# Another order of the side work around an attention loop, and a later fill of two tables

## The chip, the cores and the metric

One core of a Trainium2 chip runs the whole program in one launch. The metric is the device time of that execution in microseconds (us). The engines are PE (TensorE), ACT (ScalarE), DVE (VectorE), POOL (GpSimd) and SP (SyncE, which here issues transfers alone). Each engine works through its own list of instructions in order, and the lists meet only at semaphores.

## The reference

The input is x, 64 sequences of 128 tokens of width 512, and a context of the same shape. Cut to what matters:

```python
xn = layernorm(x)
q = rms_norm((xn @ Wq).reshape(B, S, 16, 128), qw)      # 16 heads
k = rms_norm((ctx @ Wk).reshape(B, S, 4, 128), kw)      # 4 key/value heads
v = (ctx @ Wv).reshape(B, S, 4, 128)
probs = softmax(q @ k.T / sqrt(128))                    # per head, k and v shared by 4 heads
x = x + (probs @ v).reshape(B, S, 2048) @ Wo
xn2 = layernorm(x)
# routing: 12 experts, the best two for each token, 854 places for each expert
probs = softmax(xn2 @ gate_w.T); rw, sel = top_k(probs, 2); rw = rw / rw.sum()
# each expert: silu((xs @ w1.T) * (xs @ w3.T)) @ w2.T on its tokens, weighted by rw
x = x + scatter_add(expert outputs)
```

## The kernel before, in words

The program has two stages. The first runs attention and routing over 64 blocks, a block being one sequence of 128 tokens; the second (`experts`) runs the 12 experts on gathered tokens. The change touches the first stage alone.

A block is cut into four steps, g = 0 to 3, called g0 to g3 below; one step is one key/value head with its four query heads. `body(b)` of each engine writes out the four steps by hand, and `loop` calls it for b = -1 to 2 unrolled, in a hardware loop for b = 3 to 61, and for b = 62 to 66 unrolled again. The order of the calls in `body` is the order of the instructions on that engine. Nothing reorders them, so an instruction that waits holds up all that stand behind it on its engine.

The work is a software pipeline. In step (b, g), `cur` is (b, g), `near` is two steps on, `far` three steps on, `before` one step back and `last` two steps back. In one step:

- PE computes `scores(cur)`, half of `keys(b+1)` or `values(b+1)`, `queries(far)`, in one step of four `route(b-2)` and in one `positions(b-2)`, then `out_project(last)` and `attend(before)`. Each product of full precision is made of three from high and low halves.
- DVE computes `maxima(cur)` (the row maxima of the scores, L1059 and L1062), `split_o(last)`, one side job, `normalise(cur)` (L1068, L1071), `widen_p(before)`, `split_p(cur)` (L1077), `split_q(near)` (four operations at L1050), and more side jobs of the block: `stats_x`, `sum_k` (L1024), `norm_k` (L1031), `choose` (from L1122), `count`, `residual` (L1093), `stats_2` (L1097), `norm2` (L1106) and `place` (L1147 to L1173).
- ACT computes `split_o(last)` (L927), side jobs, `exps(cur)` (four exponentials at L907), `widen_p(before)` (L921), `split_p(cur)` (L915), `split_q(near)` (four at L897) and `square_q(far)` (four at L888), with `split_x` (L862) behind that in g0 and `split_c` (L857) ahead of `split_p` in g3.
- POOL computes the low halves of x and the context (L1304, L1299), the reciprocal roots, and scatters the routing entries.
- SP issues the transposing transfers of q, p, k and xn2 (`turn_q` and so on), the loads and the stores.

The waits that matter are these. `exps(cur)` waits for `maxima(cur)`. ACT's `square_q(far)` waits for PE's `queries(far)`, and in g1 for `sum_k`. DVE's `split_p` waits for ACT's, DVE's `split_q` for ACT's (through `q_hi`). PE's `queries` waits for the `split_q` of the step before (through `q_lo`), since they share a bank; `out_project(last)` waits for DVE's `split_o(last)` (through `ot_lo`).

Ahead of the loop SP loads the weights in lots and then runs `fill_tables`, two transfers with no reader in the attention stage but the first scatter: the token table's empty entries, and 896 rows of 2 KB copied within device memory.

## Time and profile before

| | |
|---|---|
| device time, 3 runs | 2550.31, 2553.12, 2553.83 us; median 2553.12 |
| profiled execution | 2550.31 us, of which 2548.6 us from the first instruction to the last |
| share of the span busy | PE 94%, DVE 75%, ACT 71%, POOL 39% |
| granted clock of PE, mean | 0.966 |

The profile's rows give for each instruction its start and its length in us from the start of the span. The busy shares are means over a start of some 100 us, the attention loop up to about 2200 us, and the experts behind it. The length of a matmul overlaps with the next one's, so a PE that is always busy tells that it never waited, and no more.

### The profile page before, as it was taken

What the parts mean: (1) busy time and instruction counts of PE and PEld (TensorE: products, weight loads), DVE (VectorE), ACT (ScalarE), POOL (GpSimd) and SP (SyncE); (2) the same over time, 40 slices, a digit from 0 to 9 for tenths busy, and PEclk for the clock granted to TensorE, in tenths of its full rate; (3) what the DMA queues carried; (4) which work ended last, traced back from release to release, by engine and by line L of the source; (5) the groups of instructions that cost most, each with busy time, mean ns of one, the idle gap of its engine ahead of it and who ended that gap; (6) DMA issues with size and microseconds to landing.
All of it is one profiled execution on the core that took longest, in us unless ns stands there. A gap on an engine that the chain in (4) does not pass through costs nothing. (4 is left out here: it accounts for less than half of the span.)

```text
span 2548.6 us, 52734 instructions
## 1 busy us (share of the span) xinstructions
PE 2400.9 (94%) x12889; PEld 1872.0 (73%) x12889; DVE 1910.5 (75%) x5222; ACT 1811.8 (71%) x6581; POOL 992.4 (39%) x1279
## 2 busy tenths in 40 slices
PE   6999999999999999999999999999999999558885
PEld 4788888888888888888888888888888878435442
DVE  5778777787787877778778787777877878535554
ACT  4877777777777777777777777777777777424442
POOL 1233333333333333333333333333333333258885
PEclk9999999999999999999999999999999999868886
DMA  8465555555555555555555555555555555459997
GB/s 246 89 133 125 127 131 124 127 118 125 126 122 127 125 127 130 124 127 119 125 126 122 127 126 127 130 124 127 119 125 127 122 126 112 83 142 181 178 188 92
DMA packets 768403, 331.20 MB, mean 130 GB/s; under 512 B 694860, under 2 KB 695116, under 8 KB 768336
## 3 DMA queue, kind: packets, MB, share of 16 engines
q1 hardware_dynamic: 743152, 283.41, 50.0%
q0 software_dynamic: 22912, 43.16, 9.6%
q10 hardware_dynamic: 2304, 4.24, 0.5%
q8 instruction: 13, 0.21, 0.0%
q14 instruction: 22, 0.18, 0.0%
HBM read 108.15 MB, written 57.71 MB: 65 GB/s over the span
## 5 line engine op out<-in xcount | busy, mean ns | idle before, releaser
L907 ACT ACTIVATE work<-pb,small 128x128 f32<-128x128 f32 x1024 | 454.9, 454 | 215.6 <-DVE small L1062 215.6
L800 PE MATMUL pb<-wo_hi,ot_hi 128*128 128x512 f32 x1024 | 411.9, 402 | 7.9 <-DVE ot_lo L1004 7.9
L729 PE MATMUL pb<-wq_hi,x_hi 128*128 128x512 f32 x1024 | 399.6, 390 | 1.4 <-POOL x_lo L1304 1.4
L800 PE MATMUL pb<-wo_hi,ot_lo 128*128 128x512 f32 x1024 | 400.1, 391 | 0.0
L800 PE MATMUL pb<-wo_lo,ot_hi 128*128 128x512 f32 x1024 | 399.6, 390 | 0.0
L729 PE MATMUL pb<-wq_lo,x_hi 128*128 128x512 f32 x1024 | 399.4, 390 | 0.0
L729 PE MATMUL pb<-wq_hi,x_lo 128*128 128x512 f32 x1024 | 398.9, 390 | 0.0
L1050 DVE SCALAR_TENSOR_TENSOR work<-pb,small,work 128x128 f16<-128x128 f32 x1024 | 287.6, 343 | 51.5 <-ACT work L897 37.6
L888 ACT ACTIVATE pb<-pb 128x128 f32<-128x128 f32 x1024 | 289.3, 287 | 3.9 <-DVE small L1024 2.4
L897 ACT ACTIVATE work<-pb,small 128x128 f16<-128x128 f32 x1024 | 290.5, 365 | 1.3 <-DMA work<-work 0.8
L1077 DVE TENSOR_TENSOR work<-work 128x512 f16<-128x512 f32 x256 | 217.9, 851 | 93.8 <-ACT work L915 74.4
L1330 POOL TENSOR_TENSOR small<-small 128x4 f32<-128x4 f32 x256 | 273.3, 1067 | 29.5 <-POOL small L1327 18.7
L1304 POOL TENSOR_TENSOR x_lo<-work,x_hi 128x512 fp32r<-128x512 f32 x64 | 82.8, 1294 | 506.8 <-ACT x_hi L862 506.8
L927 ACT CAST ot_hi<-pb 128x512 fp32r<-128x512 f32 x256 | 150.6, 588 | 169.6 <-PE pb L788 169.4
L773 PEld LDWEIGHTS pb<-work 128*128 128x128 f16 x3072 | 172.8, 98 | 77.5 <-issue 77.5
L729 PEld LDWEIGHTS pb<-wq_hi,x_hi 128*128 128x128 f32 x1024 | 192.5, 188 | 47.1 <-POOL x_lo L1304 1.7
L773 PE MATMUL pb<-work 128*128 128x128 f16 x3072 | 216.6, 220 | 10.2 <-DMA work<-work 10.2
L800 PEld LDWEIGHTS pb<-wo_hi,ot_hi 128*128 128x128 f32 x1024 | 192.7, 188 | 45.2 <-DVE ot_lo L1004 10.0
L915 ACT CAST work<-work 128x512 f16<-128x512 f32 x256 | 158.5, 619 | 94.5 <-DVE work L1071 94.5
L729 PE MATMUL pb<-wkv_hi,c_hi 128*128 128x512 f32 x512 | 224.5, 438 | 0.0
L800 PEld LDWEIGHTS pb<-wo_hi,ot_lo 128*128 128x128 f32 x1024 | 193.0, 188 | 41.4
L729 PEld LDWEIGHTS pb<-wq_hi,x_lo 128*128 128x128 f32 x1024 | 192.4, 188 | 40.5
(144 smaller groups left out, 5224.9 us busy)
## 6 DMA issues: line engine op xcount, KB each, us to landing
work<-x SPq DMA_DIRECT2D x128, 256.0 KB
work<-cT SPq DMA_DIRECT2D x64, 256.0 KB, 2.8
work<-xT SPq DMA_DIRECT2D x64, 256.0 KB
out<-work SPq DMA_DIRECT2D x64, 256.0 KB, 2.2
xn_scratch<-work SPq DMA_DIRECT2D x64, 256.0 KB, 2.1
work<-work SPq DMA_TRANSPOSE x640, 3.1
wq_raw<-wq SPq DMA_DIRECT2D x4, 1024.0 KB, 14.4
wo_raw<-wo ACTq DMA_DIRECT2D x4, 1024.0 KB, 7.0
```

Source lines behind the costliest of these rows:

```text
L729: mm = nc.tensor.matmul(bank[:, :], lhs[a][:, c, :], rhs[b_][:, c, :], start=(c == 0 and n == 0), stop=(c == NC - 1 and n == 2))
L773: mm = nc.tensor.matmul(S_B[:, h * 128:(h + 1) * 128], qT16[:, 4 * a + h, :], kT16[:, 4 * b_ + g, :], start=(n == 0), stop=(n == 2))
L800: mm = nc.tensor.matmul(WO_B[:, :], otp[a][:, h, :], wop[b_][:, g * HPG + h, :], start=(g == 0 and h == 0 and n == 0), stop=(g == NG - 1 a ...
L888: sq = nc.scalar.activation(SQ_B[:, cols], Q_BS[g % 2][:, cols], ACT.Square, scale=1.0 / QS, accum_out=q_ssq[:, h:h + 1])
L897: hi = nc.scalar.activation(q16[:, h, :], Q_BS[g % 2][:, h * 128:(h + 1) * 128], ACT.Copy, scale=q_rms[g % 2][:, h:h + 1])
L907: ex = nc.scalar.activation(probs[:, cols], S_B[:, cols], ACT.Exp, bias=nmax[:, h:h + 1], scale=esc, accum_out=psums[:, h:h + 1])
L915: nc.scalar.copy(p16[:, HI, :], probs.rearrange("p (h t) -> p h t", h=HPG)).then_inc(p_hi, 1)
L927: nc.scalar.copy(otp[0][:, :, :], heads(OT_B)).then_inc(ot_hi, 1)
L1050: lo = nc.vector.scalar_tensor_tensor(out=q16[:, 4 + h, :], in0=Q_BS[g % 2][:, h * 128:(h + 1) * 128], scalar=q_rms[g % 2][:, h:h + 1], in ...
L1077: nc.vector.tensor_tensor(p16[:, LO, :], probs.rearrange("p (h t) -> p h t", h=HPG), p16[:, HI, :], ALU.subtract).then_inc(p_lo, 1)
L1304: nc.gpsimd.tensor_tensor(xp[1][:, :, :], raw_x.rearrange(by_chunk, c=NC), xp[0][:, :, :].bitcast(f32), ALU.subtract).then_inc(x_lo, 1)
L1330: nc.gpsimd.tensor_tensor(q_rms[g % 2], q_ms, neghalf, ALU.pow).then_inc(q_r, 1)
```

## The change

The change keeps every computation and moves calls within the lists of the five engines:

- ACT: `square_q(far)`, and `split_x` behind it in g0, go from behind `split_q` to ahead of `split_p`; `split_c` (g3) now stands behind `square_q`. `exp_diff` goes from g2 to the end of g3.
- DVE: `sum_k` goes from g2, ahead of `normalise`, to the end of g1. `norm2` goes from the end of g3 to ahead of `normalise` in g3. `copy_logits`, `count` and `choose` go one step later, and the first two to ahead of `split_p`. `place(b-2)` at the end of g3 becomes `place(b-3)` at the end of g0.
- PE: `route` and `positions` go one step later, with their waits.
- POOL: `rms_k` goes from g2 to g1, `scatter` from g0 to g1.
- SP: `turn_xn2` goes behind `turn_p` in g0, `store_xn2` ahead of it in g3. `fill_tables` goes from ahead of the loop into step g1 of block 1. The lots are renumbered, so that the first lot of Wq is split ahead of Wv's; they are loaded in the same order as before.

```diff
--- before.py
+++ after.py
@@ -554,10 +554,10 @@
             block = ctx.enter_context(nc.Block())
 
 
-            LOTS = [("k", 0), ("v", 0), ("q", 0), ("q", 1), ("q", 2), ("q", 3)] + [("o", n) for n in range(NG)]
+            LOTS = [("k", 0), ("q", 0), ("v", 0), ("q", 1), ("q", 2), ("q", 3)] + [("o", n) for n in range(NG)]
             SPLIT_FIRST = {(-1, 1): (1, 2, 3), (-1, 2): (4,), (-1, 3): (5,)}
             SPLIT_LAST = {(0, 1): (6,), (0, 2): (7,), (0, 3): (8,), (1, 0): (9,)}
-            MEANS = {(-1, 0): (2,), (-1, 1): (3,), (-1, 2): (4,), (-1, 3): (5,)}
+            MEANS = {(-1, 0): (1,), (-1, 1): (3,), (-1, 2): (4,), (-1, 3): (5,)}
 
             def lots(table, b, g):
 
@@ -670,11 +670,10 @@
                 sp.dma_start(wb[:, :], qw.broadcast_to([128, HD])).then_inc(d_small, 16)
                 sp.dma_start(work[:, 6, 0:HD], kw.broadcast_to([128, HD])).then_inc(d_small, 16)
                 load_stat(0)
-                for l in (2, 1, 3, 4, 5):
+                for l in range(1, 6):
                     load_lot(l)
                 sp.dma_start(gate[:, :, :], gateT).then_inc(d_gate, 16)
                 sp.wait_ge(s_const, 1)
-                fill_tables()
 
                 def body(b):
                     for g in range(NG):
@@ -685,8 +684,6 @@
                             turn_q(*nxt)
                         if g == 0 and live(b + 2):
                             load_c(b + 2)
-                        if g == 0 and live(b - 2):
-                            turn_xn2(b - 2)
                         if g == 1 and live(b - 1):
                             load_res(b - 1)
                         if g == 1 and live(b + 2):
@@ -696,10 +693,14 @@
                             store_x1(b - 1)
                         if g == 3 and live(b + 1):
                             turn_k(b + 1)
+                        if g == 3 and live(b - 1):
+                            store_xn2(b - 1)
                         if live(b):
                             turn_p(*cur)
-                        if g == 3 and live(b - 1):
-                            store_xn2(b - 1)
+                        if g == 0 and live(b - 2):
+                            turn_xn2(b - 2)
+                        if g == 1 and isinstance(b, int) and b == 1:
+                            fill_tables()
 
                 loop(sp, body)
                 sp.wait_ge(d_x1, 16 * NB)
@@ -778,8 +779,9 @@
                     u = 4 * b + g
                     if g == 0:
                         wait(pe, v_lo, b + 1)
+                    if g == 1:
                         wait(pe, lg_cp, b - 1)
-                    if g == 1:
+                    if g == 2:
                         wait(pe, pm, b - 1)
                     wait(pe, pt_hi, u + 1)
                     wait(pe, pt_lo, u + 1)
@@ -804,7 +806,7 @@
 
                 def route(b):
                     wait(pe, d_xT, 16 * (b + 1))
-                    wait(pe, ot_lo, min(4 * b + 8, NU) if isinstance(b, int) else 4 * b + 8)
+                    wait(pe, ot_lo, min(4 * b + 9, NU) if isinstance(b, int) else 4 * b + 9)
                     for c in range(NC):
                         nc.tensor.matmul(OT_B[:, 0:3 * E], xT16[:, c, :], gate3[:, c, :], start=(c == 0), stop=False)
                         mm = nc.tensor.matmul(OT_B[:, 0:2 * E], xT16[:, NC + c, :], gate3[:, c, 0:2 * E],
@@ -814,7 +816,7 @@
                 def positions(b):
                     wait(pe, mk, b + 1)
                     wait(pe, mac, b + 1)
-                    wait(pe, ot_lo, min(4 * b + 9, NU) if isinstance(b, int) else 4 * b + 9)
+                    wait(pe, ot_lo, min(4 * b + 10, NU) if isinstance(b, int) else 4 * b + 10)
                     nc.tensor.matmul(OT_B[:, 0:2 * E], tri[:, :], mask, start=True, stop=False)
                     nc.tensor.matmul(OT_B[:, 0:2 * E], ones_b[:, :], macc[:, :],
                                      start=False, stop=True).then_inc(pos_done, 1)
@@ -835,9 +837,9 @@
                             values(b + 1, g - 2)
                         if live(far[0]):
                             queries(*far)
-                        if g == 1 and live(b - 2):
+                        if g == 2 and live(b - 2):
                             route(b - 2)
-                        if g == 2 and live(b - 2):
+                        if g == 3 and live(b - 2):
                             positions(b - 2)
                         if live(last[0]):
                             out_project(*last)
@@ -971,26 +973,26 @@
                             split_xn2(b - 2)
                         if g == 1 and live(b):
                             split_v(b)
-                        if g == 2 and live(b - 2):
-                            exp_diff(b - 2)
                         if g == 3 and live(b + 1):
                             split_k(b + 1)
                         if live(b):
                             exps(*cur)
                         if live(before[0]):
                             widen_p(*before)
+                        if live(far[0]):
+                            square_q(*far)
+                        if g == 0 and live(b + 1):
+                            split_x(b + 1)
                         if g == 3 and live(b + 2):
                             split_c(b + 2)
                         if live(b):
                             split_p(*cur)
                         if live(near[0]):
                             split_q(*near)
-                        if live(far[0]):
-                            square_q(*far)
-                        if g == 0 and live(b + 1):
-                            split_x(b + 1)
                         if g == 1 and live(b + 1):
                             square_k(b + 1)
+                        if g == 3 and live(b - 2):
+                            exp_diff(b - 2)
                         for l in lots(SPLIT_LAST, b, g):
                             head_of_lot(l)
 
@@ -1240,34 +1242,34 @@
                             split_xn2(b - 2)
                         if g == 1 and live(b):
                             split_v(b)
-                        if g == 2 and live(b + 1):
-                            sum_k(b + 1)
                         if g == 3 and live(b + 1):
                             split_k(b + 1)
+                        if g == 3 and live(b - 1):
+                            norm2(b - 1)
                         if live(b):
                             normalise(*cur)
                         if live(before[0]):
                             widen_p(*before)
+                        if g == 2 and live(b - 2):
+                            copy_logits(b - 2)
+                        if g == 3 and live(b - 2):
+                            count(b - 2)
                         if live(b):
                             split_p(*cur)
-                        if g == 1 and live(b - 2):
-                            copy_logits(b - 2)
-                        if g == 2 and live(b - 2):
-                            count(b - 2)
                         if live(near[0]):
                             split_q(*near)
                         if g == 0 and live(b + 1):
                             stats_x(b + 1)
-                        if g == 1 and live(b - 2):
-                            choose(b - 2)
+                        if g == 0 and live(b - 3):
+                            place(b - 3)
+                        if g == 1 and live(b + 1):
+                            sum_k(b + 1)
                         if g == 2 and live(b + 1):
                             norm_k(b + 1)
+                        if g == 2 and live(b - 2):
+                            choose(b - 2)
                         if g == 2 and live(b - 1):
                             stats_2(b - 1)
-                        if g == 3 and live(b - 1):
-                            norm2(b - 1)
-                        if g == 3 and live(b - 2):
-                            place(b - 2)
                         for l in lots(SPLIT_LAST, b, g):
                             rest_of_lot(l)
 
@@ -1353,16 +1355,16 @@
                             split_x(b + 1)
                         if g == 3 and live(b + 2):
                             split_c(b + 2)
-                        if g == 2 and live(b + 1):
-                            rms_k(b + 1)
                         if live(far[0]):
                             rms_q(*far)
                         if g == 0 and live(b + 1):
                             eps_of_x(b + 1)
-                        if g == 0 and isinstance(b, int) and b == 2:
+                        if g == 1 and isinstance(b, int) and b == 2:
                             pool.wait_ge(d_sent, 32)
-                        if g == 0 and live(b - 3):
+                        if g == 1 and live(b - 3):
                             scatter(b - 3)
+                        if g == 1 and live(b + 1):
+                            rms_k(b + 1)
                         if g == 2 and live(b - 1):
                             rstd2(b - 1)
```

## Rows read from the trace of the kernel before

**Rows 1.** The page: busy us of each engine, share of the span, instructions.

```profile
PE 2400.9 (94%) x12889; PEld 1872.0 (73%) x12889; DVE 1910.5 (75%) x5222; ACT 1811.8 (71%) x6581; POOL 992.4 (39%) x1279
```

**Rows 2.** Stretches: length, busy us of each engine, granted clock, DMA share, GB/s.

```profile
50.00:100.00 50.00, 41.62 (x196) 32.24 (x197) 33.46 (x77) 35.15 (x127) 8.76 (x13) 0.85 0.42 92
...
600.00:900.00 300.00, 300.00 (x1704) 242.34 (x1703) 239.47 (x701) 232.68 (x884) 107.38 (x153) 1.00 0.56 125
```

**Rows 3.** DVE in order of time through one block: start, length, [idle before <- releaser].

```profile
1006.30 0.68 DVE L1016 BATCH_NORM_STATS2 small<-work 128x6 f32<-128x512 f32 x1
...
1007.28 0.69 DVE L1059 TENSOR_REDUCE small<-pb 128x4 f32<-128x512 f32 x1
...
1013.85 0.17 DVE L1122 MAX8 small<-small 128x8 f32<-128x12 f32 x1
...
1014.79 0.69 DVE L1093 TENSOR_TENSOR work<-work,pb 128x512 f32<-128x512 f32 x1
1015.89 0.69 DVE L1059 TENSOR_REDUCE small<-pb 128x4 f32<-128x512 f32 x1 [0.41 <-PE pb L773]
...
1017.36 0.68 DVE L1024 TENSOR_REDUCE small<-pb 128x4 f32<-128x512 f32 x1
1018.78 0.18 DVE L1068 RECIPROCAL small<-small 128x4 f32<-128x4 f32 x1 [0.74 <-ACT work L907]
...
1021.41 1.13 DVE L1050 SCALAR_TENSOR_TENSOR work<-pb,small,work 128x128 f16<-128x128 f32 x4 [0.18 <-ACT work L897]
1022.46 1.12 DVE L1031 SCALAR_TENSOR_TENSOR work<-pb,small,wqk_rows 128x128 f32<-128x128 f32 x4
1023.49 0.69 DVE L1097 BATCH_NORM_STATS2 small<-work 128x6 f32<-128x512 f32 x1
...
1024.36 0.69 DVE L1059 TENSOR_REDUCE small<-pb 128x4 f32<-128x512 f32 x1
...
1031.15 0.53 DVE L1106 TENSOR_SCALAR work<-work,small 128x512 f32<-128x512 f32 x1
1031.60 0.14 DVE L1147 TENSOR_SCALAR small<-small 128x1 f32<-128x1 f32 x1
...
1033.17 0.69 DVE L1059 TENSOR_REDUCE small<-pb 128x4 f32<-128x512 f32 x1 [0.41 <-issue]
...
1040.81 0.69 DVE L1059 TENSOR_REDUCE small<-pb 128x4 f32<-128x512 f32 x1
```

**Rows 4.** ACT in order of time, parts of g2 and of g0.

```profile
1016.88 0.46 ACT L907 ACTIVATE work<-pb,small 128x128 f32<-128x128 f32 x1 [0.99 <-DVE small L1062]
...
1018.63 0.62 ACT L921 CAST pt_hi<-work 128x512 fp32r<-128x512 f16 x1
1019.72 0.62 ACT L915 CAST work<-work 128x512 f16<-128x512 f32 x1 [0.47 <-DVE work L1071]
...
1038.62 0.29 ACT L888 ACTIVATE pb<-pb 128x128 f32<-128x128 f32 x1
...
1039.75 0.62 ACT L862 CAST x_hi<-work 128x512 fp32r<-128x512 f32 x1
1040.26 0.60 ACT L927 CAST ot_hi<-pb 128x512 fp32r<-128x512 f32 x1
```

**Rows 5.** POOL and DVE in order of time, where they meet in g3.

```profile
1028.33 1.31 POOL L1299 TENSOR_TENSOR c_lo<-work,c_hi 128x512 fp32r<-128x512 f32 x1 [2.75 <-ACT c_hi L857]
...
1028.85 1.35 DVE L1077 TENSOR_TENSOR work<-work 128x512 f16<-128x512 f32 x1 [0.35 <-ACT work L915]
```

**Rows 6.** The first 100 us: PE's longest wait in the loop (us, times, longest).

```profile
PE pb L773 <- DMA work<-work: 10.2, 1, 10.2
```

**Rows 7.** SP's issue of the copy, and DMA issues with median us to landing.

```profile
15.99 6.65 SPq L664 DMA_DIRECT2D out<-x x1
...
work<-work SPq DMA_TRANSPOSE x640, 3.1
...
out<-x SPq DMA_DIRECT2D x1, 1792.0 KB, 17.2
```

## The prediction

> **What bounds the kernel now.** I read the page's engine line first, then the kernel in stretches, then the loop instruction by instruction. The reader should see in the page that PE is busy 94% of the span [rows 1], and in the stretches that this mean hides two regimes. In the loop PE is busy 300.00 of 300 us at granted clock 1.00; in the first 100 us it is not [rows 2]. The chain of waits that ended last lies wholly in the experts, which the change leaves alone, so it tells nothing here. So in the loop PE sets the pace. Nothing that the change does to ACT, DVE, POOL or SP can make the loop faster, since PE's own work stays the same. The question is only whether the others still keep up.
>
> A block takes 33.53 us: the same DVE operation, `maxima` of g1, starts at 1007.28 and again at 1040.81 [rows 3]. I call the start of `maxima` in step g the point Mg. In the block shown M1 is 1007.28, M2 1015.89, M3 1024.36, M0 1033.17 and the next M1 1040.81, so the steps from one to the next are 8.61, 8.47, 8.81 and 7.64 us. What stands ahead of each Mg tells who was late. M2 has 0.41 us of idle DVE ahead of it, released by PE. M0 has 0.41 us put down to "issue", at the place of the loop's jump. M1 and M3 have none: there PE had already handed over the scores, and DVE came straight from other work [rows 3]. So DVE, 80% busy in the loop (239.47 of 300) [rows 2], is behind by a little in half of the steps, and its chain has only 0.41 us per block in hand that PE releases. This is the number on which the case turns.
>
> That chain goes through ACT. From M2: the exponentials start 0.99 later (1016.88), `widen_p` 2.74 later (1018.63), ACT's `split_p` 3.83 later (1019.72) [rows 4], DVE's `split_q` 5.52 later (1021.41) and it ends, by the next start, 6.57 later (1022.46) [rows 3]. Behind that come DVE's side jobs of the step, and then the next M. Busy shares don't show it, because it alternates between two engines, each of which is idle while the other works.
>
> **The change, part by part.** I add up the new chain from M to M, from these starts.
>
> *`square_q` ahead of `split_p`.* Before, ACT had 0.47 us idle between `widen_p` and `split_p` [rows 4]. Four squares take 1.13 us from start to next start (1038.62 to 1039.75) [rows 4]. They no longer lie behind `split_q`, where DVE did not wait for them, but ahead of it. `widen_p` takes 0.51 (an estimate from the other cast of this size, 1039.75 to 1040.26 [rows 4]). So `split_p` starts at M + 2.74 + 0.51 + 1.13 = M + 4.38. From there to DVE's `split_q` it is 1.69 as before (1019.72 to 1021.41), and 1.05 for it. It ends at M + 7.12 in place of M + 6.57. Queued behind it are `split_q`, and behind that DVE's tail and the next `maxima`. The squares' own wait for PE's `queries` should end before ACT comes to them once the chain is late; while it is not, that wait would only add to the chain.
>
> *g0.* `split_x` now also lies ahead of `split_p`: 0.51. It releases POOL's x_lo 0.5 us ahead of DVE's `split_p`. The trace shows what this does where c_lo does the same in g3: DVE's L1077 takes 1.35 us, not 0.69, while POOL's c_lo runs 1.31 us [rows 5]. Part of it is covered; g3's `split_q` ends at M3 + 6.79 (1031.15) against M2 + 6.57, so I price the meeting at 0.22, bounds 0 and 0.66. Behind `split_q` stand `stats_x`, 0.98 (1006.30 to 1007.28), and now `place`, which took 1.57 less the idle 0.41 = 1.16 (1031.60 to 1033.17) [rows 3]. Sum: 7.12 + 0.51 + 0.22 + 0.98 + 1.16 = 9.99.
>
> The Trainium skill, "SBUF — State Buffer", section "SBUF: two separate sides", speaks against this edit: GpSimd and a VectorE operation with two SBUF inputs take one exclusive pair of ports, and the second comes to a full stop until the first ends. By it x_lo would hold L1077 up in g0 as c_lo does in g3; without it the sum would be 0.22 a block less.
>
> *g1.* `sum_k` comes out of the idle 0.74 ahead of `normalise` [rows 3], which hid it, and goes to the tail, ahead of g2's `residual`. Each has a length of 0.68 or 0.69 [rows 3]; back to back such operations start 0.61 apart (an estimate, from four operations of 1.13 whose successor starts after 1.05: the overlap is 0.08). Sum: 7.12 + 0.61 + 0.61 = 8.34. PE's squares of k (ACT) end ahead of DVE's `split_q`, so they add nothing.
>
> *g2.* The tail is `norm_k` 1.03 (1022.46 to 1023.49), `stats_2` 0.87 (to 1024.36), and new here `choose`, 0.94 (1013.85 to 1014.79) [rows 3]. `copy_logits` falls into the time in which DVE waits for the later `split_p`: nothing; 0.2 if that cover is gone. Sum: 7.12 + 1.03 + 0.94 + 0.87 = 9.96.
>
> *g3.* Before, `split_q` ended at M3 + 6.79, c_lo included. The squares come on top, 1.13. `place` is gone, `norm2` (0.53) fits into the idle 0.74 ahead of `normalise`, and `count` hides as `copy_logits` does. The jump's 0.41 stays. Sum: 6.79 + 1.13 + 0.41 = 8.33.
>
> All four: 9.99 + 8.34 + 9.96 + 8.33 = **36.62 us a block** against 33.53, which PE sets. So the chain through ACT and DVE takes over as the bound, and a block costs **3.09 us** more. PE gets the same 3.09 us of idle time, ahead of `out_project` (it waits for `split_o`, which follows M) and ahead of `queries` (it waits for `q_lo`). PE's own work is 33.53 / 4 = 8.38 us a step, so it falls behind DVE in none by more than 0.05 and gains 1.6 in g0 and g2. Bounds: without either meeting of POOL and DVE's surplus (0.22) and with the side jobs overlapping better (0.3) 2.6; with the full 0.66, covers gone and 0.2 of semaphore time, 3.7.
>
> *The rest.* Blocks 3 to 62 have all parts of the chain: 60 x 3.09 = 185. Blocks 0 to 2 lack `place` and partly `choose`, and their chain was already the bound for some steps, so they take the additions nearly in full: 5 (bounds 2 and 9). At the start, `sum_k` moves out from behind the weights' scaling and lets `norm_k` start 0.7 earlier; PE's stall of 10.2 us at the first scores [rows 6] shrinks by that, -1 (bounds -10 and 0, the stall itself). PE's `route` and `positions` and POOL's edits keep their length and lie in slack. The last blocks drain with `place` one step later: 1.
>
> `fill_tables` blocks SP for 6.65 us at the copy, and the copy landed 17.2 us after issue, where a transpose lands in 3.1 [rows 7]. In the loop it stands ahead of `turn_q`, for the scores of the step after the next call. I take 3 once; bounds 0 (all within the chain's slack) and 14 (17.2 less 3.1). The Trainium skill, "DMA: Bandwidth & Descriptors", section "Queues, rings and completion order", has descriptors consumed in ring order on each DMA engine, so a transpose issued after the copy could not overtake it; by that the upper bound would be the likelier, 11 us more.
>
> Total on the profiled execution: 2550.3 + 185 + 5 - 1 + 1 + 3 = 2743. The median of the runs lies 2.8 above the profiled one, so **2746 us**, 7.6% slower.
>
> **The rivals.** *PE stays the bound.* ACT is busy 232.68 of 300 us [rows 2], DVE 80%, no work is added, and moving `square_q` to where ACT was idle reads like a gain. If the added pieces did fall into idle time, the loop would keep its 33.53. The time would be 2553 from the loop, less up to 10.2 [rows 6] from a start without the fill's traffic, plus up to 14 for the fill: 2543 to 2567. It decides if the new chain is at or under 33.53, that is if my sum is 3.09 too high; the 0.41 of slack by itself would have to be eight times what it is. Against it: each edit to the order is on the chain by its own row. Chance 0.07, of which 0.04 on the faster side.
>
> *A part is covered.* If ACT's squares were to overlap with DVE's waits so that only the moved DVE jobs count, or the jobs and not the squares, the addition is about half, 1 to 2.4 a block: 2615 to 2700. Chance 0.08.
>
> *PE's clock falls too.* In the stretch from 50 to 100 us, with idle gaps, the granted clock is 0.85 and PE is busy 41.62 of 50 [rows 2]; in the loop, with no gap, it is 1.00. The new gaps, at most 9.99 - 8.38 = 1.6 us in one step, could bring the lower level back each block. PE has 3.09 us a block to absorb that. A fall of 0.15 over a block of 33.5 us of work costs 0.15 / 0.85 x 33.5 = 5.9, so 2.8 more than it has: 2746 + 60 x 2.8 = 2914. Against it: the gaps are spread and short. Chance 0.06.
>
> **How the numbers follow.** The forecast has 0.79. Its own bounds are 2550 + 60 x 2.6 + 2 - 10 = 2698 and 2550 + 60 x 3.7 + 9 + 1 + 14 = 2796, with the 2.8 of the median about 2701 and 2799. Those ends need all small terms on one side, so 2700 to 2800 holds nearly all of the forecast's weight and a touch of the neighbours: a little under 8 in 10. I leave out the other three cases, which lie wide apart. About 0.2% (5 us) is what a measurement of this kernel can tell from no change. Faster by more has 0.04, within it 0.03, slower 0.93.
>
> **What the changed kernel's profile would show.** Right: PE busy some 91 to 92% of a loop stretch, with waits on `ot_lo` (L1004 of before) and on `q_lo` (L1050 of before); `maxima` 36 to 37 us apart from block to block, with steps near 10.0, 8.3, 10.0 and 8.3; no wait of `maxima` for PE's scores; DVE's `split_p` in g0 at 1.35 us. The step on the squares is right if ACT goes from `widen_p` to the squares and from them to `split_p` with no idle time. The fill shows as one gap of PE in block 1. Wrong: PE at 300 of 300, or `maxima` released by PE or by a transfer, or a granted clock under 1 in the loop. A miss of a dependency, above all a new one that ties `square_q` to a PE which is itself late, would make the block longer than 36.6; an ACT that starts `exps` earlier relative to `maxima` would make it shorter.

## The result and the profile after

The changed kernel takes 2714.69 us (median of 4 runs, 2709.59 to 2715.43) against 2553.3 us for the kernel before. The ratio is 1.063, 95% interval 1.0612 to 1.0648: slower, as forecast, and inside the range, 31 us below the predicted 2746. The profiled execution took 2715.45 us, its span 2713.7 us.

First the page's engine line and the kernel in stretches, to be held against [rows 1] and [rows 2] (length, busy us of PE, PEld, DVE, ACT, POOL, granted clock, DMA share, GB/s).

```profile
PE 2468.4 (91%) x12889; PEld 1854.0 (68%) x12889; DVE 1932.4 (71%) x5222; ACT 1776.6 (65%) x6581; POOL 1032.3 (38%) x1279
```

```profile
50.00:100.00 50.00, 37.75 (x188) 28.81 (x189) 30.62 (x70) 31.61 (x114) 10.19 (x13) 0.90 0.43 90
100.00:150.00 50.00, 41.15 (x213) 32.13 (x212) 31.68 (x72) 32.46 (x121) 13.57 (x18) 0.93 0.56 120
...
600.00:900.00 300.00, 288.48 (x1576) 222.21 (x1576) 226.26 (x646) 214.29 (x836) 103.95 (x141) 1.00 0.53 116
```

The number of instructions is the same, and in the loop every engine does less in 300 us than before: PE 1576 matmuls for 1704. The instruction counts show the loss better than PE's busy time, which fell by 4% only, since the lengths of matmuls overlap and cover part of each gap. The clock of this stretch stays at 1.00. At 0.93 for 100 to 150 us it does not; that is the stall in block 1, taken up with the fill below.

The waits of PE, its weight loads (PEld), DVE and ACT from 300 to 2100 us, 50 blocks (us, times, longest):

```profile
PE pb L820 <- DVE ot_lo L1006: 47.0, 50, 1.2
PEld pb L802 <- DVE ot_lo L1006: 27.2, 50, 0.6
PEld pb L730 <- DVE work L1052: 30.7, 103, 0.5
PE pb L730 <- POOL c_lo L1301: 11.9, 50, 0.3
```

```profile
ACT work L909 <- DVE small L1064: 429.6, 200, 3.3
DVE work L1079 <- ACT work L917: 219.2, 200, 1.5
DVE small L1070 <- ACT work L909: 156.2, 200, 1.3
DVE work L1052 <- ACT work L899: 36.3, 100, 1.0
```

Every wait of DVE in the loop is now on ACT, and ACT's exponentials (L909) wait for DVE's maxima in every step. No `maxima` waits for PE any more, in no step of 50 blocks; PE waits for DVE instead, most at `positions` (L820), and its weight loads also at `out_project` (L802) and `queries` (L730). So a chain between two engines has taken over. Here it is through one block, DVE in order of time (L1061 is `maxima`, L1059 of [rows 3]; L1079 `split_p`, L1052 `split_q`):

```profile
1003.34 0.68 DVE L1061 TENSOR_REDUCE small<-pb 128x4 f32<-128x512 f32 x1
...
1008.88 1.36 DVE L1079 TENSOR_TENSOR work<-work 128x512 f16<-128x512 f32 x1 [1.42 <-ACT work L917]
1010.17 1.11 DVE L1052 SCALAR_TENSOR_TENSOR work<-pb,small,work 128x128 f16<-128x128 f32 x4
1011.21 0.68 DVE L1018 BATCH_NORM_STATS2 small<-work 128x6 f32<-128x512 f32 x1
...
1013.26 0.69 DVE L1061 TENSOR_REDUCE small<-pb 128x4 f32<-128x512 f32 x1
...
1020.37 0.68 DVE L1026 TENSOR_REDUCE small<-pb 128x4 f32<-128x512 f32 x1
...
1021.56 0.69 DVE L1061 TENSOR_REDUCE small<-pb 128x4 f32<-128x512 f32 x1
...
1028.67 1.12 DVE L1033 SCALAR_TENSOR_TENSOR work<-pb,small,wqk_rows 128x128 f32<-128x128 f32 x4
...
1031.44 0.69 DVE L1061 TENSOR_REDUCE small<-pb 128x4 f32<-128x512 f32 x1
...
1038.26 1.11 DVE L1052 SCALAR_TENSOR_TENSOR work<-pb,small,work 128x128 f16<-128x128 f32 x4
1039.29 0.68 DVE L1061 TENSOR_REDUCE small<-pb 128x4 f32<-128x512 f32 x1
```

Mg is, as in the prediction, the start of `maxima` in step g: M0 is 1003.34, M1 1013.26, M2 1021.56, M3 1031.44 and the next M0 1039.29. `split_q` ends 7.87 us after M0, 7.11 after M1 and M2 (forecast 7.12) and 7.85 after M3. And ACT in g0, from `widen_p` through the squares, `split_x` and `split_p` (against [rows 4]):

```profile
1006.07 0.62 ACT L923 CAST pt_hi<-work 128x512 fp32r<-128x512 f16 x1
1006.60 0.26 ACT L890 ACTIVATE pb<-pb 128x128 f32<-128x128 f32 x1
...
1007.72 0.61 ACT L864 CAST x_hi<-work 128x512 fp32r<-128x512 f32 x1
1008.23 0.63 ACT L917 CAST work<-work 128x512 f16<-128x512 f32 x1
```

There is no idle time between them: squares 1.12 us, `split_x` 0.51, both wholly ahead of `split_p`.

Over blocks 3 to 62 (the first M0 of block 3 at 176.12, of block 63 at 2334.76) a block takes 2158.64 / 60 = 35.98 us; before it was 33.53 by the same count.

### The profile page after: what moved, and what is told of

The parts are those of the page before. It is cut to its first block and busy times, and to the rows that moved or that the text cites. A ratio compares the mean times of both kernels' runs of the same rounds, so it can differ in the third digit from the quotient of the medians.

```text
span 2713.7 us, 52797 instructions
## 1 busy us (share of the span) xinstructions
PE 2468.4 (91%) x12889; PEld 1854.0 (68%) x12889; DVE 1932.4 (71%) x5222; ACT 1776.6 (65%) x6581; POOL 1032.3 (38%) x1279
## 5 line engine op out<-in xcount | busy, mean ns | idle before, releaser
L909 ACT ACTIVATE work<-pb,small 128x128 f32<-128x128 f32 x1024 | 455.1, 455 | 552.7 <-DVE small L1064 552.7
L1079 DVE TENSOR_TENSOR work<-work 128x512 f16<-128x512 f32 x256 | 259.7, 1015 | 281.0 <-ACT work L917 281.0
L802 PE MATMUL pb<-wo_hi,ot_hi 128*128 128x512 f32 x1024 | 418.0, 408 | 18.0 <-DVE ot_lo L1006 10.7
L730 PE MATMUL pb<-wq_hi,x_hi 128*128 128x512 f32 x1024 | 410.9, 401 | 5.2 <-DVE work L1052 5.1
L802 PE MATMUL pb<-wo_hi,ot_lo 128*128 128x512 f32 x1024 | 400.7, 391 | 0.0
L730 PE MATMUL pb<-wq_lo,x_hi 128*128 128x512 f32 x1024 | 400.0, 391 | 0.0
L802 PE MATMUL pb<-wo_lo,ot_hi 128*128 128x512 f32 x1024 | 400.0, 391 | 0.0
L730 PE MATMUL pb<-wq_hi,x_lo 128*128 128x512 f32 x1024 | 399.6, 390 | 0.0
L1052 DVE SCALAR_TENSOR_TENSOR work<-pb,small,work 128x128 f16<-128x128 f32 x1024 | 286.8, 340 | 54.7 <-ACT work L899 54.6
L1329 POOL TENSOR_TENSOR small<-small 128x4 f32<-128x4 f32 x256 | 107.5, 420 | 551.9 <-ACT pb L890 551.9
L890 ACT ACTIVATE pb<-pb 128x128 f32<-128x128 f32 x1024 | 280.5, 274 | 2.7 <-PE pb L730 2.7
L1332 POOL TENSOR_TENSOR small<-small 128x4 f32<-128x4 f32 x256 | 257.9, 1008 | 29.6 <-POOL small L1329 18.9
L730 PEld LDWEIGHTS pb<-wq_hi,x_hi 128*128 128x128 f32 x1024 | 192.2, 188 | 81.4 <-DVE work L1052 38.9
L802 PEld LDWEIGHTS pb<-wo_hi,ot_hi 128*128 128x128 f32 x1024 | 192.3, 188 | 79.7 <-DVE ot_lo L1006 45.9
L730 PE MATMUL pb<-wkv_hi,c_hi 128*128 128x512 f32 x512 | 226.9, 443 | 14.0 <-POOL c_lo L1301 14.0
L802 PEld LDWEIGHTS pb<-wo_hi,ot_lo 128*128 128x128 f32 x1024 | 192.5, 188 | 41.9
L730 PEld LDWEIGHTS pb<-wq_hi,x_lo 128*128 128x128 f32 x1024 | 192.2, 188 | 41.7
L730 PEld LDWEIGHTS pb<-wq_lo,x_hi 128*128 128x128 f32 x1024 | 192.4, 188 | 36.9
L802 PEld LDWEIGHTS pb<-wo_lo,ot_hi 128*128 128x128 f32 x1024 | 192.9, 188 | 34.0
```

Of the source, the lines that this page charges most:

```text
L730: mm = nc.tensor.matmul(bank[:, :], lhs[a][:, c, :], rhs[b_][:, c, :], start=(c == 0 and n == 0), stop=(c == NC - 1 and n == 2))
L802: mm = nc.tensor.matmul(WO_B[:, :], otp[a][:, h, :], wop[b_][:, g * HPG + h, :], start=(g == 0 and h == 0 and n == 0), stop=(g == NG - 1 a ...
L890: sq = nc.scalar.activation(SQ_B[:, cols], Q_BS[g % 2][:, cols], ACT.Square, scale=1.0 / QS, accum_out=q_ssq[:, h:h + 1])
L909: ex = nc.scalar.activation(probs[:, cols], S_B[:, cols], ACT.Exp, bias=nmax[:, h:h + 1], scale=esc, accum_out=psums[:, h:h + 1])
L1052: lo = nc.vector.scalar_tensor_tensor(out=q16[:, 4 + h, :], in0=Q_BS[g % 2][:, h * 128:(h + 1) * 128], scalar=q_rms[g % 2][:, h:h + 1], in ...
L1079: nc.vector.tensor_tensor(p16[:, LO, :], probs.rearrange("p (h t) -> p h t", h=HPG), p16[:, HI, :], ALU.subtract).then_inc(p_lo, 1)
```

## The experiments

Ratios are to the kernel before, run on the same chip as each experiment, which took 2546 to 2549 us there. "Block" is the mean distance of `maxima` of g0 over some 57 blocks of the loop.

**ACT's order alone.** The kernel before, with this edit in ACT's body and no other:

```diff
                         if live(before[0]):
                             widen_p(*before)
+                        if live(far[0]):
+                            square_q(*far)
+                        if g == 0 and live(b + 1):
+                            split_x(b + 1)
                         if g == 3 and live(b + 2):
                             split_c(b + 2)
                         if live(b):
                             split_p(*cur)
                         if live(near[0]):
                             split_q(*near)
-                        if live(far[0]):
-                            square_q(*far)
-                        if g == 0 and live(b + 1):
-                            split_x(b + 1)
```

> The kernel before, with one edit: ACT's square_q(far) and split_x stand ahead of split_p, split_c behind square_q, as in the changed kernel; DVE, PE, POOL and SP keep the order of before. Theory (the chain from maxima to maxima through ACT and DVE is the bound, and the squares are most of it): split_q ends 7.87, 7.11, 7.11 and 7.85 us behind maxima in g0 to g3, as in the changed kernel, and before's tails stand behind it (0.87; 0.94 + 0.61; 1.03 + 0.88; 0.45 + 1.16 + 0.41), so a block takes 36.2 us and the kernel some 2553 + 60 x 2.7 + 5 = 2720 us, as slow as the whole change or slower. Rival (the moved DVE jobs are what costs, the squares fall into ACT's idle time): 2553 to 2560. Rival (half and half): about 2630.

Measured: 2728.63 us, ratio 1.0713 (1.069 to 1.0736), a block 36.37 us (36.2 expected), steps 8.8, 8.65, 9.0 and 9.9. Two `maxima` of g0, one block apart:

```profile
1155.03 0.69 DVE L1059 TENSOR_REDUCE small<-pb 128x4 f32<-128x512 f32 x1 [0.41 <-issue]
...
1191.39 0.69 DVE L1059 TENSOR_REDUCE small<-pb 128x4 f32<-128x512 f32 x1 [0.41 <-issue]
```

So this one edit is enough, and it costs more alone than within the whole change. The other edits take 0.4 us a block back from it: `norm2` is hidden (0.45) and the loop's jump is free (0.41, below), against 0.6 for `sum_k` and some smaller terms.

**All but ACT's order.** The changed kernel with the same lines put back, here the gist of it:

```diff
-                        if live(far[0]):
-                            square_q(*far)
...
                         if live(near[0]):
                             split_q(*near)
+                        if live(far[0]):
+                            square_q(*far)
```

> The changed kernel with ACT's old order: square_q, split_x and split_c back where they stood before (exp_diff stays at the end of g3, since choose moved); all other edits stay. Theory: the chain is 6.57 to 6.79 us up to split_q's end in each step, plus the new tails, together 26.5 + 6.1 = 32.6 us a block, under PE's 33.53, so PE sets the pace again and the time is 2553 us plus 5 to 9 for the fill and the first blocks: 2558 to 2562. Rival (sum_k and choose in the tails cost about 1.5 a block by themselves): 2640.

Measured: 2582.73 us, ratio 1.0145 (1.0123 to 1.0167), a block 33.99 us. Three quarters of the loss are gone; but the expectation of "no cost" missed by 0.45 us a block. Its DVE rows show two things that the sum of 32.6 did not have:

```profile
1023.96 0.70 DVE L1158 TENSOR_SCALAR small<-small 128x2 f32<-128x2 f32 x1
...
1025.33 0.69 DVE L1061 TENSOR_REDUCE small<-pb 128x4 f32<-128x512 f32 x1
...
1032.67 0.69 DVE L1026 TENSOR_REDUCE small<-pb 128x4 f32<-128x512 f32 x1 [0.67 <-ACT pb L875]
```

A small operation of `place` in g0 takes 0.70 us, not 0.15, while POOL computes x_lo. And with ACT's old order the squares of k come late in g1, so that `sum_k` in its new place waits 0.67 us for them. The two make 0.55 + 0.67 = 1.2 us, which brings 32.6 to 33.8; the last 0.2 I have not placed. No idle time released by PE is left on DVE: the chain is the bound here too, by a little.

**The same with `sum_k` back as well.** `sum_k` (DVE) and `rms_k` (POOL) return to g2, as in the diff of the next experiment, and ACT's order is as in the one before:

> The changed kernel with two edits undone: ACT's order as before, and sum_k and rms_k back in g2. Theory: with ACT's order alone undone a block took 33.99 us with no idle time released by PE in the loop, and DVE waited 0.67 us in g1 for ACT's squares of k ahead of sum_k; without sum_k there (0.67 + 0.60) the chain is 32.7 us, under PE's 33.53, and PE sets the pace again: ratio 1.003 to 1.006, of which 0.003 is the fill. Rival (place and choose in their new steps cost by themselves): the block stays at 33.9 us, ratio 1.013.

Measured: 2555.33 us, ratio 1.0023 (1.0013 to 1.0033), a block 33.51 us. PE sets the pace again, as DVE's list of waits over 300 to 2100 us says:

```profile
DVE small L1061 <- PE pb L774: 37.7, 53, 0.7
```

`maxima` waits for the scores once a block. So `place`, `choose`, `route` and the others in their new steps cost nothing by themselves: they lie in a chain that has room for them. What is left of the ratio is the fill, below.

**`sum_k` back, the squares left ahead.** The changed kernel with the two lines of g1 back in g2 (DVE's edit; POOL's `rms_k` likewise):

```diff
+                        if g == 2 and live(b + 1):
+                            sum_k(b + 1)
                         if g == 3 and live(b + 1):
                             split_k(b + 1)
...
-                        if g == 1 and live(b + 1):
-                            sum_k(b + 1)
```

> The changed kernel with sum_k (DVE) and rms_k (POOL) back in g2, sum_k ahead of normalise; the rest as changed. Theory: sum_k takes 0.60 us out of the tail of g1 and falls into the 1.34 us in which DVE waits for the exponentials in g2, where it costs nothing; a block takes 35.97 - 0.60 = 35.37 us, the kernel 2714 - 36 = 2678, ratio 1.049 to the one before. Rival (PE or POOL hold the steps too, since norm_k waits for POOL's root): the time stays within 10 us of 2714.

Measured: 2678.41 us, ratio 1.051 (1.0491 to 1.0529), a block 35.43 us, the step of g1 7.7 in place of 8.3. So the 0.6 us are on the chain in g1 and free in g2.

**`split_x` back.** The changed kernel with one cast of ACT moved back:

```diff
                         if live(far[0]):
                             square_q(*far)
-                        if g == 0 and live(b + 1):
-                            split_x(b + 1)
...
                         if live(near[0]):
                             split_q(*near)
+                        if g == 0 and live(b + 1):
+                            split_x(b + 1)
```

> The changed kernel with only ACT's split_x (g0) back behind split_q; square_q stays ahead of split_p. Theory: the 0.51 us of the cast leave the chain and with them the meeting of POOL's x_lo and DVE's split_p (1.36 us for it against 0.69, of which 0.24 are on the chain), so a block takes 35.95 - 0.75 = 35.2 us and the kernel 2714 - 45 = 2669. Rival (the meeting costs nothing on the chain): 35.44 us a block, 2684. Rival (the two engines don't meet on a port, DVE's operation is longer for another reason): its length stays at 1.36 us and the time is 2684.

Measured: 2662.52 us, ratio 1.0451 (1.0428 to 1.0474), a block 35.23 us. In g0 DVE's `split_p` is back at its short length, and POOL's x_lo now runs behind it:

```profile
1023.27 0.69 DVE L1079 TENSOR_TENSOR work<-work 128x512 f16<-128x512 f32 x1 [0.90 <-ACT work L917]
```

```profile
1024.86 1.28 POOL L1306 TENSOR_TENSOR x_lo<-work,x_hi 128x512 fp32r<-128x512 f32 x1 [6.42 <-ACT x_hi L864]
```

A block is 0.75 us shorter. The cast itself is 0.51 of that, which leaves 0.24 for the meeting. In the changed kernel POOL's x_lo stood here:

```profile
1008.41 1.29 POOL L1306 TENSOR_TENSOR x_lo<-work,x_hi 128x512 fp32r<-128x512 f32 x1 [4.88 <-ACT x_hi L864]
```

It ran to 1009.70. DVE's `split_p` of the same block (1008.88 to 1010.24, above) ended 0.54 us behind it, somewhat less than the 0.69 that the operation takes alone. So DVE stood still until POOL was nearly or wholly through. The Trainium skill, "SBUF — State Buffer", section "SBUF: two separate sides", says that of two such operations the one that starts first keeps the shared ports to its end while the other is blocked, and the trace agrees with it.

**`place` back at the loop's jump.** The changed kernel with `place(b - 2)` at the end of g3 in place of `place(b - 3)` at the end of g0:

```diff
-                        if g == 0 and live(b - 3):
-                            place(b - 3)
...
                         if g == 2 and live(b - 1):
                             stats_2(b - 1)
+                        if g == 3 and live(b - 2):
+                            place(b - 2)
```

> The changed kernel with DVE's place back at the end of g3 (for block b-2), just ahead of the loop's jump; the rest as changed. Theory (the 0.41 us put down to issue ahead of maxima of g0 in the kernel before comes from DVE's sequencer having no long operation to run ahead of: eleven short ones, each with a wait, stand ahead of the jump; where four long ones stand there, as in the changed kernel, the jump is free): the jump's 0.4 comes back, a block takes 36.35 us, the kernel 2714 + 59 x 0.41 = 2738. Rival (the jump costs nothing in a chain that is bound by ACT and DVE, wherever place stands): 35.95 us a block and 2714, no change.

Measured: 2745.73 us, ratio 1.0784 (1.0762 to 1.0807), a block 36.55 us, so 0.57 more than with the change as it is; 0.41 were expected. The idle time is back in the rows, ahead of `maxima` of g0:

```profile
1016.70 0.14 DVE L1149 TENSOR_SCALAR small<-small 128x1 f32<-128x1 f32 x1
...
1017.69 0.16 DVE L1175 TENSOR_TENSOR small<-small 128x2 int32<-128x2 f32 x1
1018.27 0.69 DVE L1061 TENSOR_REDUCE small<-pb 128x4 f32<-128x512 f32 x1 [0.42 <-issue]
```

The last operation ends at 1017.85, the next starts at 1018.27. In the changed kernel, where four operations of `split_q` stand ahead of the same jump, it starts 1.03 us after the start of those four, with no gap. The same two operations where the blocks are unrolled, so with no jump between them, ahead of block 63 of this run:

```profile
2368.70 0.16 DVE L1175 TENSOR_TENSOR small<-small 128x2 int32<-128x2 f32 x1
2368.79 0.69 DVE L1061 TENSOR_REDUCE small<-pb 128x4 f32<-128x512 f32 x1
```

There the idle time is absent, so it belongs to the jump. It stands ahead of `maxima` of g0 in blocks 4 to 61, 58 times, once for each jump back of the 59 rounds, here and in the kernel before. So the jump costs 0.42 us behind short operations and nothing behind long ones. The Trainium skill, "Perfetto Trace Analysis", section "Per-instruction lifecycle: what the profiler-reported window actually captures", describes a sequencer of DVE that pushes instructions into a queue ahead of the engine; a jump taken while the queue holds 1 us of work would be hidden. That would explain what is seen here, but no run shows the queue itself. About 0.1 of the further 0.16 us lies in g2 (9.96 for 9.88); the rest is not placed.

**The fill.** The changed kernel with `fill_tables()` back ahead of the loop, and the kernel before with it moved into block 1. The edit of the second (the first is its reverse):

```diff
                 sp.wait_ge(s_const, 1)
-                fill_tables()
...
                         if g == 3 and live(b - 1):
                             store_xn2(b - 1)
+                        if g == 1 and isinstance(b, int) and b == 1:
+                            fill_tables()
```

> The changed kernel with fill_tables back ahead of the loop on SP; the rest as changed. Theory (the step from maxima of g2 to that of g3 in block 1 took 15.43 us in place of 9.9 because the transposes stand behind the copy): that step goes back to 9.9 and the time falls by 5.5 us, a ratio of 0.998 to the changed kernel, 1.061 to the one before. Rival (the fill at the start costs as much there): no difference.

> The kernel before, with fill_tables moved into step g1 of block 1, as the only edit. Theory: there it costs one stall of PE of some 5 us (15.4 us in the changed kernel for a step of PE's 8.4 would be 7, less what the buffers hold), while the start gains at most 1, since the stall at the first scores was 9.3 us with the fill gone and 10.2 with it: ratio 1.002. Rival (the start was held back by the fill's traffic): 5 to 10 us faster, 0.997.

Measured: 2700.9 us, ratio 1.0598 (1.0582 to 1.0615), 0.003 below the changed kernel's 1.063; and 2556.56 us, ratio 1.0032 (1.0021 to 1.0043). By either ratio the late fill costs about 8 us (0.0032 of 2550), with bounds of 5 and 11 by the second; the first is too close to its noise to say more. The traces are sharper. By `maxima`, the step from g2 to g3 of block 1 takes 15.43 us in the changed kernel and 9.04 with the fill at the start; in the kernel before 8.48, and 15.68 with the late fill: 6.4 and 7.2 us. It is one stall of PE, for the transposed queries, in both kernels, here in the changed one and then in the one before with the late fill:

```profile
128.01 1.46 PE L774 MATMUL pb<-work 128*128 128x128 f16 x12 [5.85 <-DMA work<-work]
```

```profile
123.19 1.43 PE L774 MATMUL pb<-work 128*128 128x128 f16 x12 [5.09 <-DMA work<-work]
```

A transpose of q took up to 10.7 us to land, 3.2 in the median. The copy ahead of it took 0.75 us to issue and landed 10.5 us after that issue began, both less than at the start of the kernel before (6.65 and 17.2). PE's clock fell with the stall. These are the stretches of the changed kernel around the gap, in the columns of [rows 2]:

```profile
120.00:125.00 5.00, 2.16 (x10) 1.46 (x8) 1.59 (x3) 1.77 (x10) 1.21 (x2) 0.99 0.62 206
125.00:130.00 5.00, 1.99 (x14) 1.90 (x15) 0.78 (x3) 1.61 (x5) 0.00 (x0) 0.50 0.71 157
130.00:135.00 5.00, 5.00 (x20) 4.01 (x19) 4.65 (x13) 2.44 (x10) 0.82 (x2) 0.83 0.29 54
135.00:140.00 5.00, 5.00 (x33) 3.98 (x31) 3.46 (x8) 4.74 (x18) 2.65 (x3) 1.00 0.43 107
```

PE stood idle for 5.85 us up to 128.01. The granted clock from 125 to 130 us was 0.50, the lower of its two levels (1.2 GHz of 2.4), and from 135 us on it was back at 1.00. With the fill at the start the stretch from 100 to 150 us has a clock of 1.00.

No gain at the start can be told from the runs. The first `maxima` is at 54.90 us in both placements of the kernel before, and at 54.95 (late fill) and 52.57 (early) in the changed one; over the profiles of all these kernels, one of each, it lies between 52.57 and 57.06.

**A dose of DVE work in the kernel before.** Two more statistics of the same rows, in the tail of g2 (the edit also reserves the cells for their results, left out here):

```diff
+                    for _ in range(2):
+                        nc.vector.bn_stats(spare[_], x_res)
                     nc.vector.bn_stats(bn_2, x_res).then_inc(b2_done, 1)
```

> The kernel before with a dose of DVE work: two more statistics of the same rows (0.61 us each, into cells that nobody reads) ahead of the one in stats_2, in the tail of g2; the output stays the same. Theory (the chain from maxima to maxima has 0.41 us in hand per block, the idle time released by PE ahead of maxima of g2): 1.22 of dose less 0.41 is 0.81 us a block, 2553 + 63 x 0.81 = 2604, ratio 1.020, and the 0.41 is gone. Rival (DVE is idle 20% of the loop, 6.7 us a block, and takes 1.22 more in it): no change, 1.000. Rival (every us on DVE counts in full): 1.030.

Measured: 2617.01 us, ratio 1.0269 (1.0252 to 1.0287), a block 34.62 us: 1.09 of a dose of 1.20 us. The idle time ahead of `maxima` of g2, which I had counted as slack, is still there at 0.31 us. The slack is not. The rows that show why are PE's own waits, from 300 to 2100 us:

```profile
PE pb L730 <- POOL x_lo L1307: 43.4, 52, 0.8
```

PE now waits 0.8 us in every block for x_lo. In the kernel before, where PE waited for x_lo once in that stretch and for 0.3 us, ACT's `split_x` stands at the end of g0, behind `split_q`, so a late `maxima` delays it, POOL's x_lo after it, and PE's `queries` in g1, and PE then is late with the scores of g2. Read so, PE's waiting and DVE's waiting for PE are parts of one loop, and the dose lengthens all of it; no run takes the wait for x_lo away by itself. Only some 0.1 us was free.

## Why the prediction was right, and what was off in it

**The bound changes over: right.** The step on which the case turned was that ACT's squares ahead of `split_p` lengthen the chain from `maxima` to `maxima`, and that this chain was close to PE's pace. ACT's order alone gives 1.0713; without it and `sum_k` the ratio is 1.0023. DVE's waits in the loop are all on ACT.

**The four steps.** Forecast 9.99, 8.34, 9.96 and 8.33 us, measured 9.92, 8.30, 9.88 and 7.85. `split_q`'s end at 7.12 behind M came out at 7.11. The meeting of x_lo and `split_p`, priced at 0.22, came to 0.24; `sum_k` in the tail, 0.61, was 0.60.

**The largest mis-sized term is the jump in g3.** I carried the 0.41 us put down to "issue" [rows 3] over into the new chain as a fixed cost. It went away with `place`. A block costs 2.44 us more and not 3.09, which over 60 blocks is 39 us of the total; the jump is 25 of it, and the rest is spread over the four steps, 0.04 to 0.08 each. `place` moved to a step in which it costs 1.16 us, and took 0.41 of jump out of the one it left.

**The rest of the sum.** Blocks 0 to 2 and the fill together took 121.2 us from the first `maxima` to that of block 3, against 106.2: 15 us where 5 + 3 were forecast. The fill is 6.4 of it by the step that it stalls, so my 3 was too low. The upper bound of 14 was too high, since it took the copy's 17.2 us from the start of the kernel, and in block 1 the copy landed in 10.5. That leaves 8.6 for the rest of blocks 0 to 2, where I had 5. The Trainium skill ("DMA: Bandwidth & Descriptors", "Queues, rings and completion order") has descriptors consumed in ring order on each DMA engine, which had pointed above my 3; the trace agrees so far that the transpose, issued 0.9 us behind the copy, landed 1.1 us behind it. My step from there to "could not overtake it" went too far, as the same section lets a later transfer finish its write first. The first `maxima` is at 54.95 us after and 54.90 before, so of the gain of 1 at the start nothing shows. From the first `maxima` of block 63 to the end it takes 3.5 us more and not 1; 2 of them lie in block 63 and the rest in and behind the drain. Together: 2550.3 + 60 x 2.44 + 15 + 3.5 = 2715, the profiled execution. The forecast of 2743 for it was 28 high because 39 too much in the loop was partly made up by too little elsewhere; some of its closeness is luck.

**What the profile should show.** Right: the spacing near 36 us, no `maxima` released by PE, `split_p` of g0 at 1.36 us, squares without idle time around them, a clock of 1.00 in the loop, one gap in block 1. Wrong: PE's busy share, said to fall to 91 or 92% and at 96%, since the modelled lengths of matmuls cover small gaps (by the count of matmuls, 1576 for 1704, it did fall to 92%); and one wait that I had not named, of PE for c_lo in g0, 0.24 us a block (`split_c` now stands behind the squares).

**The slack of the kernel before** was put at 0.41 us a block, from the idle time ahead of M2. The dose shows about 0.1. For this change it made no difference, because PE's time and not the slack entered the sum. It would have misled for a change that adds 0.3 us. The prediction had PE wait for the others only as far as they were late at `maxima`. That held for the changed kernel, where `split_x` comes early; the dose shows that in the kernel before x_lo ties PE to the chain as well.

**The rivals.** "PE stays the bound" is out by the first experiment. "A part is covered" is out: each piece tried, the squares with the cast, the cast, `sum_k`, came back in full or nearly so when moved. No fall of PE's clock showed in the hardware loop, where PE waited 1.2 us at the longest; it did fall once, with the gap of 5.85 us in block 1.

## What to carry to other kernels

Where an engine is busy 100% and the others 80%, write down the chain that closes from one step to the next through the other engines, with the starts from the trace, before anything is moved within it. An instruction moved ahead of one that another engine waits for is paid in full as soon as that chain is the bound, even if it fills idle time of its own engine; moved work belongs where its engine waits for a part of the chain that is running elsewhere, as `sum_k` ahead of `normalise`. An idle time is slack only if what releases it does not itself depend on the late engine; a small dose of added work measures the slack directly.

## What the runs showed of the hardware

- A loop's jump on DVE cost 0.41 to 0.42 us behind eleven operations of some 0.15 us, and nothing behind four of 1.11 us in all. Where the blocks are unrolled, the idle time behind the eleven was absent.
- A DVE operation of 0.69 us with both inputs in SBUF took 1.36 us when it started 0.5 us after a POOL operation of 1.29 us on SBUF. A DVE operation on 2 columns took 0.70 us for 0.15 in the same kind of meeting.
- A copy of 1.8 MB within device memory ahead of the transposes on one queue held a transpose for up to 10.7 us against 3.2. The copy itself landed in 10.5 us there, and in 17.2 us when it stood behind the loads of the weights.
- With one gap of 5.85 us on PE the granted clock fell to 0.50; in the loop, where PE waited 1.2 us at the longest, the clock stayed at 1.00.
